# A ninth embedding table kept in SBUF, in less room: 107 x 104 products, 23 row slots, a new order of PE

**Profile.** One profiled execution on the slowest core, in us unless ns is written; L12 is line 12 of the kernel. 1 busy time (PEld: TensorE's weight loads), 2 busy tenths in 40 slices (PEclk: granted clock), 3 DMA queues, 4 the chain that ended last, 5 costly groups with the idle time before them and its releaser, 6 DMA issues.

```text
span 605.2 us, 8012 instructions
## 1 busy us (share of the span) xinstructions
PE 456.2 (75%) x2976; PEld 409.2 (68%) x2976; DVE 231.1 (38%) x713; ACT 236.1 (39%) x429; POOL 301.1 (50%) x294
## 2 busy tenths in 40 slices
PE   6109966785858869594968779697695959969977
PEld 4108855674747659493967759586594939869976
DVE  6007672460617034440716216170344404441322
ACT  2006632361415244251624236253352415426734
POOL 6754875456654736456371554627364264650000
PEclk9758877888778859797895959889696777969999
DMA  8911131111210212111120111202121111210000
GB/s 221 265 39 28 31 79 44 36 45 48 58 43 20 58 34 60 42 41 53 27 71 16 48 43 31 70 20 58 33 54 46 27 43 40 63 31 15 22 14 1
DMA packets 21637, 30.54 MB, mean 50 GB/s; under 512 B 6960, under 2 KB 15864, under 8 KB 21472
## 3 DMA queue, kind: packets, MB, share of 16 engines
q0 software_dynamic: 9216, 18.89, 11.8%
q1 hardware_dynamic: 12041, 10.91, 7.1%
q10 hardware_dynamic: 343, 0.24, 0.1%
HBM read 26.86 MB, written 0.01 MB: 44 GB/s over the span
## 4 chain that ended last, share of the span: by engine, by line
PE 61%; another core or an unknown queue 18%; issue 13%; ACT 5%; DVE 2%; ACTq 1%; DMA 1%
PE ps_gram L336 20%; PE ps_feat L315 11%; PE ps_feat L317 11%; PE ps_mlp L345 9%; PE ps_feat L279 4%; PE ps_feat L289 2%; ACT feat L524 2%; PE ps_feat L312 2%; ACT feat L537 1%; DVE hot L761 1%; PE ps_mlp L352 1%; DVE z L510 1%; PE ps_mlp L411 1%; DMA ids_few<-in_ids_kept 1%
## 5 line engine op out<-in xcount | busy, mean ns | idle before, releaser
L263 POOL DMA_INDIRECT rows<-in_tbl,ids_now x288 | 300.5, 1043 | 241.2 <-PE ps_feat L279 147.3
L761 DVE TENSOR_SCALAR hot<-ids_all,row_no 125x256 fp32r<-125x256 f32 x512 | 145.1, 357 | 52.9 <-remote 42.3
L315 PE MATMUL ps_feat<-hot,table_hi 125*128 125x256 f32 x480 | 137.4, 317 | 37.0 <-issue 35.1
L336 PE MATMUL ps_gram<-feat 128*123 128x108 f32 x1024 | 150.9, 310 | 17.5 <-issue 9.0
L336 PEld LDWEIGHTS ps_gram<-feat 128*123 128x123 f32 x1024 | 142.0, 224 | 25.9 <-issue 15.2
L317 PE MATMUL ps_feat<-hot,table_lo 125*128 125x256 f32 x480 | 134.7, 312 | 29.7 <-issue 29.6
L510 DVE COPY z<-ps_gram 27x208 f32<-27x208 f32 x128 | 46.9, 366 | 259.9 <-remote 172.7
L315 PEld LDWEIGHTS ps_feat<-hot,table_hi 125*128 125x128 f32 x480 | 103.7, 216 | 43.6 <-issue 40.8
L317 PEld LDWEIGHTS ps_feat<-hot,table_lo 125*128 125x128 f32 x480 | 104.2, 217 | 35.1 <-issue 35.0
L510 ACT COPY z<-ps_gram 27x208 f32<-27x208 f32 x128 | 41.6, 325 | 203.1 <-remote 134.4
L524 ACT COPY feat<-ps_feat 128x512 f32<-128x512 f32 (+1 forms) x80 | 76.0, 978 | 13.2 <-remote 11.5
(11 more groups left out here) (57 smaller groups left out, 319.5 us busy)
## 6 DMA issues: line engine op xcount, KB each, us to landing
rows<-in_tbl,ids_now POOLq DMA_INDIRECT x288
table_lo_before<-in_tbl SPq DMA_DIRECT2D x8, 448.0 KB
dense<-in_dense_t SPq DMA_DIRECT2D x8, 128.0 KB
w_lo_before<-in_w SPq DMA_DIRECT2D x1, 1024.0 KB
zp_lo_before<-in_dense_t SPq DMA_DIRECT2D x8, 128.0 KB
zp_lo_before<-z SPq DMA_DIRECT2D x15, 39.0 KB
zp_lo_before<-z SPq DMA_DIRECT2D x15, 36.0 KB
w_lo_before<-in_w SPq DMA_DIRECT2D x1, 512.0 KB
```

The costliest lines, as they stand in the source:

```text
L263: nc.gpsimd.indirect_dma_start(rows[:, row_at(t, f), :], None, gathered[f], bass.IndirectOffsetOnAxis(ap=ids_now[:, t, f:f + 1], axis=0),) ...
L315: nc.tensor.matmul(result, table_hi[:, CHUNK_AT[n] + ch, :], columns, start=first, stop=False)
L336: mm = nc.tensor.matmul(ps_gram[at % 2][0:FOUR, c, 0:4 * F], four[:, 0:FOUR], four.rearrange("d (j f) -> d j f", f=FPAD)[:, :, 0:F], start ...
L761: op = nc.vector.tensor_scalar(hot[0:VROWS, u % HOTS, c, :], ids[0:VROWS, k, :], row_no[0:VROWS, no + UNIT * i + c:no + UNIT * i + c + 1], ...
```

**Starting point.**

- time, 3 runs: 601.14, 605.72, 610.44 us; median 605.72
- profiled execution: 607.05 us; span of its instructions 605.2 us
- mean granted TensorE clock: 0.82
- busy: PE, DVE, ACT, POOL: 456.2, 231.1, 236.1, 301.1 us
- DMA: 30.54 MB, mean 50 GB/s

**Reference program.**

```python
e = jnp.stack([tbl_0[ids[:, 0]], ..., tbl_25[ids[:, 25]]], axis=1)   # (2048, 26, 128)
combined = jnp.concatenate([e, r_dense_x[:, None, :]], axis=1)        # (2048, 27, 128)
interact = jnp.einsum('bfd,bgd->bfg', combined, combined)
z = interact[:, triu_i, triu_j]                                       # 351 pairs
h = jnp.concatenate([z, r_dense_x], axis=1)                           # 479
h = jnp.maximum(h @ W_top1 + b_top1, 0.0)                             # 512
h = jnp.maximum(h @ W_top2 + b_top2, 0.0)                             # 256
y = h @ W_top3
```

**Patch.** One of the tables of 1250 rows, the first of them, is kept too: 125 partitions x 10 chunks. It is alone in a fifth pair. So 17 tables are gathered, in groups of 4, 4, 4, 4 and 1. Room is found for it:

- `ROWS` from 30 to 23 slots, `HOTS` from 10 to 8 units, `IDS` from 3 to 2 places; `ids_few` and `ids_few_no` share one place, and `y` lies in `hid2`.
- `feat` without gaps: 27 columns a sample instead of 32. A product takes 107 weight columns (the last one of four samples isn't needed) by 104 moving columns (without each sample's first).
- Blocks no longer start at multiples of 32 partitions. A copy takes all partitions from 0 (or 64) up to the end of its block, so what lies ahead of the block is copied with it. All four copies of a batch go by one engine: DVE for even batches, ACT for odd ones. `z` holds two tiles instead of four, as [partition][tile and place][feature][32 samples].
- A rectangle is packed by four DMAs, one for each of the four samples of a product: 36 a tile. `zp` is laid out by 32 samples, so that 3 features x 32 samples are one run on both sides. For the last tile SP issues 17, ACT 13, POOL 6.
- `ids_few_no` has 128 partitions, zero from the sixth partition on, and the ids matmuls run over all 128.
- `load_ids` has three DMAs and waits for the ids matmuls of the half before.
- PE's order, and ACT's and DVE's with it, is made anew; in the tail the dense part of the last layer 1 comes before layer 2 of the half before.

```diff
-CHUNKS = [8] * 8
+CHUNKS = [8] * 8 + [10]
...
-HOTS = 10
-IDS = 3
+HOTS = 8
+IDS = 2
...
-ROWS = GATHERED + 12
+ROWS = GATHERED + 6
...
-FPAD = 32
-FOUR = 3 * FPAD + F
+FOUR = 4 * F
+LOWER = F - 1
...
+FROM_ROW = (0, 0, 0, 64)
+PLACE = (0, 1, 2, 0)
+PLACES = 3
...
-PACK = 16 * len(RECTS)
+PACK = 16 * 4 * len(RECTS)
+PACKS = [(i, j) for i in range(len(RECTS)) for j in range(4)]
+LAST_BY_SP, LAST_BY_ACT, LAST_BY_POOL = PACKS[:17], PACKS[17:30], PACKS[30:]
...
+        at = (nc.sbuf_base + 31) // 32 * 32
+        ids_few_no = ctx.enter_context(nc.sbuf_tensor("ids_few_no", [P, 2, HALF], F32R, align_bytes=32))
+        ids_few = nc.alloc_sbuf_tensor_at("ids_few", [PAIRS, 2, HALF], I32, offset=at)
...
-        feat = [sb(f"feat{i}", [P, P * FPAD]) for i in range(FEATS)]
+        feat = [sb(f"feat{i}", [P, P * F]) for i in range(FEATS)]
...
-        z = sb("z", [P, TABLES, P])
-        zp_hi = sb("zp_hi", [P, ZP_CHUNKS, HALF], F32R)
-        zp_lo, zp = zip(*[lo(f"zp_lo{i}", [P, ZP_CHUNKS, HALF]) for i in range(2)])
+        z = sb("z", [P, 2 * PLACES, TABLES, GROUPED])
+        zp_hi = sb("zp_hi", [P, 8, ZP_CHUNKS, GROUPED], F32R)
+        zp_lo, zp = zip(*[lo(f"zp_lo{i}", [P, 8, ZP_CHUNKS, GROUPED]) for i in range(2)])
...
+        def pack_rects(eng, t, rects, done=None):
+            h = t // 2
+            eng.wait_ge(z_by_dve, BATCHES // 2 * (t + 1) + (t == TILES - 1))
+            eng.wait_ge(z_by_act, BATCHES // 2 * (t + 1))
+            for i, j in rects:
                 (g, height), at = RECTS[i], RECT_AT[i]
-                eng.dma_start(zp[h % 2][at:at + height, 0:WIDTH, P * (t % 2):P * (t % 2 + 1)],
-                              z[q:q + height, g - 1:g - 1 + WIDTH, :]).then_inc(packed[t % 4], 16)
+                eng.dma_start(zp[h % 2][at:at + height, 4 * (t % 2) + j, 0:WIDTH, :],
+                              z[F * j:F * j + height, PLACES * (t % 2) + PLACE[j], g - 1:g - 1 + WIDTH, :]
+                              ).then_inc(done or packed[t % 2], 16)
...
-                    sp.wait_ge(ids_few_ready, h)
+                    sp.wait_ge(ids_spread, PAIRS * h)
...
                 if at >= 2:
-                    pe.wait_ge(z_by_act, at - 1)
-                    pe.wait_ge(z_by_dve, at - 1)
+                    pe.wait_ge([z_by_dve, z_by_act][at % 2], at // 2)
                 for c in range(BATCH):
-                    four = x[:, P * (BATCH * b + c):P * (BATCH * b + c + 1)]
-                    mm = nc.tensor.matmul(ps_gram[at % 2][0:FOUR, c, 0:4 * F], four[:, 0:FOUR],
-                                          four.rearrange("d (j f) -> d j f", f=FPAD)[:, :, 0:F], start=True, stop=True)
+                    four = x[:, FOUR * (BATCH * b + c):FOUR * (BATCH * b + c + 1)]
+                    mm = nc.tensor.matmul(ps_gram[at % 2][0:FOUR - 1, c, 0:4 * LOWER], four[:, 0:FOUR - 1],
+                                          four.rearrange("d (j f) -> d j f", f=F)[:, :, 1:F], start=True, stop=True)
...
 # PE, even(t)
                 products(t - 1, 2)
                 spread_ids(h + 1, 0)
+                look_up(h, 3)
+                spread_ids(h + 1, 1)
+                layer2(h - 3, 0)
+                turn(t, 2)
+                look_up(h, 4)
+                turn(t, 3)
                 products(t - 1, 3)
-                spread_ids(h + 1, 1)
-                look_up(h, 3)
-                turn(t, 2)
-                layer2(h - 3, 0)
-                turn(t, 3)
+                spread_ids(h + 1, 2)
                 turn(t, 4)
...
 # PE, odd(t)
                 products(t - 1, 2)
-                spread_ids(h + 1, 2)
+                look_up(h + 1, 0)
                 products(t - 1, 3)
-                look_up(h + 1, 0)
+                spread_ids(h + 1, 3)
+                layer1(h - 2, 0)
                 turn(t, 2)
-                layer1(h - 2, 0)
-                spread_ids(h + 1, 3)
                 layer1(h - 2, 1)
                 look_up(h + 1, 1)
                 turn(t, 3)
                 layer1(h - 2, 2)
+                spread_ids(h + 1, 4)
                 turn(t, 4)
...
-            if t >= 4 and b == 0:
-                eng.wait_ge(packed[t % 4], PACK * (t // 4))
+            if t >= 2 and b < 2:
+                eng.wait_ge(packed[t % 2], PACK * (t // 2))
+            first, stop = groups[0], groups[-1] + 1
+            for j in range(4):
+                rows_of = slice(FROM_ROW[j], F * j + LOWER)
+                op = copy(z[rows_of, PLACES * (t % 2) + PLACE[j], :, BATCH * b + first:BATCH * b + stop],
+                          ps_gram[at % 2][rows_of, first:stop, LOWER * j:LOWER * (j + 1)].rearrange("p c g -> p g c"))
```

**Effect.** Run time went down by 3.7%.

The changed kernel takes 586.52 us (median of 10 runs, 577.61 to 593.36) where the kernel before took 608.77 beside it: a ratio of 0.963, 95% interval 0.956 to 0.971. It is faster, by about half of what was forecast (565). The profiled execution took 579.51 us, span 577.7, mean granted clock 0.873 in place of 0.82; the medians lie 22.3 us apart, the two profiled spans 27.5.

What follows compares the result with a forecast made beforehand. PE was taken as the bound by shares, held up by POOL's trains of gathers. From 607.05 us, -34 (six pairs), -10 (start) and +2 (tail) gave 565 us; range 522 to 622, its own case alone 540 to 590.

Steps and rivals of the forecast that it cites:

- Rival 2: Pauses keep their sum because trains are not their cause: pairs 70.5 + 1.4 us, 614 us in all; chance 0.19.
- the layout of the trains: POOL's gathers in a pair of tiles: three trains of 8, 9 and 9 in place of 12 and 18.
- rival 1: POOL's trains of gathers fall apart: 57.5 us a pair, 521 us in all; chance 0.13.
- my sum of 64.8: Time of a pair of tiles: 45.5 us of PE's work plus 19.3 lost to trains, 5.7 less than before.
- my formula: PE's loss to a POOL train: its length plus 2.7 us, less 6, times 0.85; 19.3 us a pair.
- rival 3: Slower: more pauses, each with its own restart; five pauses, 75 us a pair, 631 us in all; chance 0.20.
- PE's work: PE's time a pair without waits: 44.1 us before, +1.4 for ninth table, ids, transposes and cheaper products, 45.5 after.
- my bound for the weight columns: PE's batch of products if weight columns set the pace: 107/123, 1.53 us, where 1.63 was taken.
- The start: Before the pairs: 21 gathers before the first turn instead of 30, 11 us earlier; with other terms, -10 us.
- I take 0.43, as the run is contiguous: SP's queue: a pack DMA takes 0.43 us, as the tables' loads do, 15.6 us a tile; other bound 0.83.
- SP issues 17 packs in 7.3 us: In the tail, for 6 packs in 5.0 us before; with layer 1's dense third done earlier, tail +2 us.
- Hidden edits: Copies of a batch on one engine, DVE's added one-hot builds, HOTS 8, IDS 2: hidden behind PE in the pairs.

**Why the prediction was right or wrong.**

**The sign and the cause: right.** The trains are the cause of the long pauses, by three edits that change POOL's trains and leave PE's order and work as they are: shorter through fewer slots (0.895), longer through coarser waits (672 us), parted by gaps (0.844). Rival 2 is out with them. The Trainium skill (SBUF — State Buffer, section "SBUF: two separate sides") has PE wait on no one at its ports; read as "POOL's gathers cost PE nothing", the runs do not agree: 521.68 us with gaps, 615.33 for the kernel before beside it. But the same bytes on the same queue cost PE nothing as plain loads, so what stops PE need not be a port of SBUF. How a gather does it, no run shows. Two signs I had named missed: DVE's longest remote idleness is 11.3 us, not under 10, and beside trains of 4 to 9 there are one of 13 and one of 17.

**The pairs: -34 forecast, -52.5 measured.** The step that failed is the layout of the trains, 8, 9 and 9 a pair. In three of the six pairs the 8 came as laid out (turn 0 and turn 1 of the odd tile), and in the last three, from 309.3 on, both trains of 9 fell apart into 4 and 5. That was rival 1's mechanism, to which I gave 0.13. Its 57.5 us was not reached: a pair without a train over 5 takes 60.9 us, 16 above the 44.8, and my sum of 64.8 has no term for that beside the long trains. With the packs from DRAM the gathers alone hold a pair at 60.6, with plain loads SP's packs alone at 55.7; how the two share the 16 us I did not take apart. The price of a train for 8 gathers, 5.7 us by my formula, is neither confirmed nor refuted by the 4.0 to 8.05 of the long trains. Two of the six pairs (64.2 and 70.4 us) have trains of 17 and 13 besides, the nearest to rival 3, which is not the rule. That 61.8 lies near my 64.8 is in part luck: fewer trains, and a cost beside them that I had put at nothing.

**PE's work: right.** 45.5 forecast, 44.8 measured with nothing else binding. A batch of products takes 1.50 us, from the chain of the changed kernel:

```profile
373.05 1.50 PE ps_gram L357 x16
```

I took 1.63; it came out near 1.53, my bound for the weight columns.

**The start: right.** -10 forecast, -12.4 measured, with the first copy at 32.01 for "near 32". The train of 21 still holds PE; gaps gave 30 us there, in the kernel before and on top of the change.

**The tail: wrong, and here the other half of the gain went.** The step that failed is "I take 0.43, as the run is contiguous", and with it "SP issues 17 packs in 7.3 us". The row I leaned on, the tables' loads, reads DRAM; a pack reads SBUF, as did the packs before at 0.83, the nearer row. I had kept 0.83 as a bound, but only asked whether it hides in a pair (60 of 65 us, it does: 54 of 61). I never carried it to the end of the queue. There it is the whole story: 72 packs from 464.6, 53 more from 521.6, the last at 562.0. With the tail at the measured +37, the forecast for the pairs and the start would have given about 600. As it is, the pairs came out 18.5 us better than forecast and the tail 35 worse; that the two misses are of opposite sign, and the total no further from 565, is luck. The list of what would prove me wrong did name it: packs near 0.83 us, and ACT waiting for packs.

**Hidden edits: right, as far as shown.** HOTS, IDS, one engine a batch, the waiting `load_ids`: with gathers and packs out of the way the pair is 44.8 us, so none of them binds.

**The change as a whole.** The slots give 0.895 by themselves; with all the rest it is 0.963. The packs in 36 DMAs cost 37 us of tail, and over the slots alone the ninth table and the new order brought the pairs nothing that shows (61.8 against 61.6 us).

**What to carry to other kernels.**

Where an engine stands idle for "remote", lay POOL's timeline beside it: here trains of gathers stopped PE, and in the kernel before a gap of 1.5 us after every four was worth 15% with nothing else changed. Try such a gap in each kernel anew: in the changed one it gained only at the start. When one DMA becomes four, take its price from a row with the same source memory, and follow the queue past the steady state to its last entry, where no further work hides it. An edit that makes room may owe its gain to a side effect; undo the rest around it and see.

**What was not expected of the hardware.**

- Gathers issued by POOL hold PE up and plain loads of the same size on the same queue do not: remote idleness of ACT's copies of look-ups 88.3 us against none.
- In the kernel before, four gathers and a gap of 1.5 us free PE (521.68 us); a gap of about 0.9 us (588.59) or stretches of six (588.60) do not. In the changed kernel the same gap leaves the pairs at 63.0 us, for 61.1 without.
- A DMA of 2 to 26 rows of 384 bytes takes, on the mean, SP's queue 0.76 us when it reads SBUF and 0.40 us when it reads DRAM; on POOL's queue the SBUF form takes 25.13/50 = 0.50.
